# Key projection of a resampler attention: two f32 matmuls replaced by five one-pass matmuls on rounded and rest parts

## The edit

The context is loaded raw into two buffers (the 64-row part twice, into both halves of the partitions). ScalarE rounds it into `float32r` tiles, VectorE subtracts to get the rest, and the weights are split once in the same way. Keys are then the sum of five matmuls on rounded operands. The std row is split too, and is sent three times (rounded, rounded, rest) to rows 64 to 66 of a third operand, 39 transfers for an input. `sc` and `e` move into a buffer that is free in this block. Sending the rows is parted from the loads, at the same visits.

```diff
+    SPLIT_GROUP = {12: 0, 10: 1, 8: 2, 6: 3}
+    SEND_ROWS = {14: 0, 12: 1, 11: 2, 9: 3}
...
-        xT1, xT2 = sb("xT1", [P, 3, GROUP]), sb("xT2", [CL, 3, GROUP])
+        raw1, raw2 = sb("raw1", [P, 2, GROUP]), sb("raw2", [P, 2, GROUP])
+        xH, xL = sb("xH", [P, 2, GROUP], F32R), sb("xL", [P, 2, GROUP], F32R)
+        xHL = sb("xHL", [P, 2, GROUP], F32R)
+        xS = sb("xS", [ROWS, 3, GROUP], F32R)
...
                 def load_group(c, g):
                     w, n = c * 4 + g, size(g)
+                    if w >= 2:
+                        sp.wait_ge(x_hi, w - 1)
+                        sp.wait_ge(x_lo, w - 1)
+                    cols = slice(g * GROUP, g * GROUP + n)
+                    sp.dma_start(raw1[:, w % 2, 0:n], t["ctxT1"][c, :, cols]).then_inc(group_in[w % 2], 16)
+                    for i in range(2):
+                        sp.dma_start(raw2[i * DHEAD:(i + 1) * DHEAD, w % 2, 0:n],
+                                     t["ctxT2"][c, :, cols]).then_inc(group_in[w % 2], 16)
+
+                def send_rows(c, g):
+                    w, n = c * 4 + g, size(g)
                     done = w - 3
                     if done >= 0:
                         sp.wait_ge(projected, done // 4 * VISITS + min(done % 4 * 2 + 2, VISITS))
...
                     sp.wait_ge(rows_out, c + 1)
                     for i in range(-(-n // P)):
                         r = min(P, n - i * P)
-                        sp.dma_start(xT2[CL - 1:CL, w % 3, i * P:i * P + r],
-                                     std_rows[g * 4 + i:g * 4 + i + 1, c % 2, 0:r]).then_inc(group_in[w % 3], 16)
-
+                        for row, x in enumerate((0, 0, 1)):
+                            sp.dma_start(xS[DHEAD + row:DHEAD + row + 1, w % 3, i * P:i * P + r].bitcast(F32),
+                                         std_rows[g * 4 + i:g * 4 + i + 1, c % 2, x, 0:r].bitcast(F32)).then_inc(rows_in[w % 3], 16)
+
+                sp.wait_ge(bias_lo, 1)
+                for row, x in enumerate((0, 1, 0)):
+                    sp.dma_start(wS[DHEAD + row:DHEAD + row + 1, :].bitcast(F32), bias_parts[CL - 1:CL, x, :].bitcast(F32)).then_inc(bias_in, 16)
                 for v in range(3):
                     load_for_stats(0, v)
...
                 def project(c, p):
...
-                        nc.tensor.matmul(out, w1[:, dims], xT1[:, x, 0:n], start=True, stop=False)
-                        last = nc.tensor.matmul(out, w2[:, dims], xT2[:, x, 0:n], start=False, stop=True)
+                        hi, lo, low = xH[:, x % 2, 0:n], xL[:, x % 2, 0:n], xHL[:, x % 2, 0:n]
+                        nc.tensor.matmul(out, wH[:, dims], hi, start=True, stop=False)
+                        nc.tensor.matmul(out, wL[:, dims], hi, start=False, stop=False)
+                        nc.tensor.matmul(out, wH[:, dims], lo, start=False, stop=False)
+                        nc.tensor.matmul(out, wHH[:, dims], low, start=False, stop=False)
+                        last = nc.tensor.matmul(out, wS[:, dims], xS[:, x % 3, 0:n], start=False, stop=True)
...
+                def round_context(c, g):
...
+                    nc.scalar.copy(xH[:, w % 2, 0:n], raw1[:, w % 2, 0:n])
+                    nc.scalar.copy(xS[0:DHEAD, w % 3, 0:n], raw2[0:DHEAD, w % 2, 0:n])
+                    nc.scalar.copy(xHL[:, w % 2, 0:n], raw2[:, w % 2, 0:n]).then_inc(x_hi, 1)
...
+                def split_context(c, g):
+                    w, n = c * 4 + g, size(g)
+                    dve.wait_ge(x_hi, w + 1)
+                    nc.vector.tensor_tensor(xL[:, w % 2, 0:n], raw1[:, w % 2, 0:n], xH[:, w % 2, 0:n].bitcast(F32), ALU.subtract)
+                    low = xHL[DHEAD:P, w % 2, 0:n]
+                    nc.vector.tensor_tensor(low, raw2[DHEAD:P, w % 2, 0:n], low.bitcast(F32), ALU.subtract).then_inc(x_lo, 1)
```

More of the change, by code:

```diff
@@ L2493, in _ @@
                     last.then_inc(transposed, 1)
-DHEAD_SCALE = 64 ** -0.5
+DHEAD = 64
+DHEAD_SCALE = DHEAD ** -0.5
 def unit_rms_block(nc, m, q_tok, kv_tok, qT, klT, gk, H):
@@ L2564, in resampler_attention_block @@
     LOAD_GROUP = {14: 0, 12: 1, 11: 2, 9: 3}
+    SPLIT_GROUP = {12: 0, 10: 1, 8: 2, 6: 3}
+    SEND_ROWS = {14: 0, 12: 1, 11: 2, 9: 3}
+    ROWS = DHEAD + 3
+    F32R = mybir.dt.float32r
     with ctx:
@@ L2567, in resampler_attention_block @@
         ctok = sb("ctx_tok", [P, 8, 2, CT])
-        xT1, xT2 = sb("xT1", [P, 3, GROUP]), sb("xT2", [CL, 3, GROUP])
+        raw1, raw2 = sb("raw1", [P, 2, GROUP]), sb("raw2", [P, 2, GROUP])
+        xH, xL = sb("xH", [P, 2, GROUP], F32R), sb("xL", [P, 2, GROUP], F32R)
+        xHL = sb("xHL", [P, 2, GROUP], F32R)
+        xS = sb("xS", [ROWS, 3, GROUP], F32R)
+        wH, wL = sb("wH", [P, HD], F32R), sb("wL", [P, HD], F32R)
+        wHH, wS = sb("wHH", [P, HD], F32R), sb("wS", [ROWS, HD], F32R)
+        bias_parts = sb("bias_parts", [CL, 2, HD], F32R)
         stats, mv = sb("stats", [P, MT, 6]), sb("mv", [P, 4, MT, 2])
@@ L2571, in resampler_attention_block @@
         root = sb("std_and_rms", [P, 3, MT + MT * H])
-        std_rows = sb("std_rows", [MT, 2, P])
+        std_all = sb("std_all", [MT, P])
+        std_rows = sb("std_rows", [MT, 2, 2, P], F32R)
         rstd = sb("rstd", [P, 3, MT])
@@ L2580, in resampler_attention_block @@
         vl = sb("vl", [P, HD])
-        sc, e = sb("scaled", [P, 2, 2 * W]), sb("e", [P, 2, 2 * W])
+        sc, e = (m.xnT[:, n, :].rearrange("p (x n) -> p x n", x=2) for n in range(2))
         el = sb("e_latents", [P, W])
@@ L2597, in resampler_attention_block @@
         tok_in = [sem(f"tok_in{k}") for k in range(8)]
-        group_in = [sem(f"group_in{k}") for k in range(3)]
+        group_in = [sem(f"group_in{k}") for k in range(2)]
+        rows_in = [sem(f"rows_in{k}") for k in range(3)]
+        w_hi, w_lo, bias_hi, bias_lo, bias_in = (sem(x) for x in ("w_hi", "w_lo", "bias_hi", "bias_lo", "bias_in"))
+        x_hi, x_lo = sem("x_hi"), sem("x_lo")
+        rows_copied, rows_hi = sem("rows_copied"), sem("rows_hi")
         stats_done, var_parts, var_done = sem("stats_done"), sem("var_parts"), sem("var_done")
@@ L2657, in load_group @@
                         sp.wait_ge(projected, done // 4 * VISITS + min(done % 4 * 2 + 2, VISITS))
-                    cols = slice(g * GROUP, g * GROUP + n)
-                    sp.dma_start(xT1[:, w % 3, 0:n], t["ctxT1"][c, :, cols]).then_inc(group_in[w % 3], 16)
-                    sp.dma_start(xT2[0:CL - 1, w % 3, 0:n], t["ctxT2"][c, :, cols]).then_inc(group_in[w % 3], 16)
                     sp.wait_ge(rows_out, c + 1)
@@ L2676, in _ @@
                             load_group(c, g)
+                    for ahead, g in SEND_ROWS.items():
+                        c, v = at(k, ahead)
+                        if v == 0 and real(c):
+                            send_rows(c, g)
                     c, v = at(k, 6)
@@ L2715, in _ @@
                 pe.wait_ge(loaded, 16)
+                pe.wait_ge(w_lo, 1)
+                pe.wait_ge(bias_in, 48)
+                hold_waits(pe, m)
                 def scores(c, v):
@@ L2739, in project @@
                     w, (g, js) = c * VISITS + p, GROUPS_OF_SLOT[p]
-                    n, x = size(g), (c * 4 + g) % 3
-                    pe.wait_ge(group_in[x], group_count(c, g))
+                    n, x = size(g) + size(g) % 2, c * 4 + g
+                    pe.wait_ge(x_hi, x + 1)
+                    pe.wait_ge(x_lo, x + 1)
+                    pe.wait_ge(rows_in[x % 3], rows_count(c, g))
                     if w >= 2:
                         pe.wait_ge(keys_out, w - 1)
+                    hold_waits(pe, m)
                     for y, j in enumerate(js):
@@ L2746, in project, with rows_count @@
                         dims = slice(j * P, (j + 1) * P)
-                        nc.tensor.matmul(out, w1[:, dims], xT1[:, x, 0:n], start=True, stop=False)
-                        last = nc.tensor.matmul(out, w2[:, dims], xT2[:, x, 0:n], start=False, stop=True)
+                        hi, lo, low = xH[:, x % 2, 0:n], xL[:, x % 2, 0:n], xHL[:, x % 2, 0:n]
[4 more added lines that the diff above has]
+                        last = nc.tensor.matmul(out, wS[:, dims], xS[:, x % 3, 0:n], start=False, stop=True)
                     last.then_inc(projected, 1)
-                def group_count(c, g):
+                def rows_count(c, g):
                     w = c * 4 + g
-                    return sum(16 * (2 + -(-size(x % 4) // P)) for x in range(w % 3, w + 1, 3))
+                    return sum(16 * 3 * -(-size(x % 4) // P) for x in range(w % 3, w + 1, 3))
                 def norms(c, p):
@@ L2835, in _ @@
                 act.wait_ge(set_up, 6)
+                nc.scalar.copy(bias_parts[CL - 1:CL, 0, :], w2[CL - 1:CL, 0:HD]).then_inc(bias_hi, 1)
+                nc.scalar.copy(wH[:, :], w1[:, 0:HD])
+                nc.scalar.copy(wHH[0:DHEAD, :], w2[0:DHEAD, 0:HD])
+                nc.scalar.copy(wHH[DHEAD:P, :], w2[0:DHEAD, 0:HD]).then_inc(w_hi, 1)
+                def round_context(c, g):
```

(53 more changed lines are left out.)

## The program it belongs to

```python
def layernorm(x, g, b): ...
def rmsnorm(x, gamma):
    norm = jnp.sqrt(jnp.sum(x * x, axis=-1, keepdims=True)) * x.shape[-1] ** (-0.5)
    return x / jnp.maximum(norm, RMS_EPS) * gamma
# x: context (16, 1601, 192); latents (16, 64, 256); 4 heads of 64
# keys and values of the context:  layernorm(x) @ Wkv.T
# keys and values of the latents:  latents @ Wlkv.T
# queries and keys are brought to unit rms per head; softmax over
# the 1601 context rows (masked) and the 64 latent rows; then Wo and bo
```

## The kernel as it stood

| | us |
|---|---|
| time, median of 3 (5219.52 to 5234.64) | 5219.63 |
| profiled execution's own time | 5219.0 |
| its span | 5217.2 |
| stretch of the changed block with scores on TensorE (2047 to 2578) | 531 |
| TensorE busy in 2150 to 2250 | 100.00 of 100 |
| VectorE, ScalarE, GpSimd busy in the same | 43.62, 46.33, 7.31 |
| granted TensorE clock in the same, share of full | 1.00 |
| DMA share in the same | 0.39 |
| row transfers `xT<-std_rows` on SyncE's queue, 208 of them: shortest, median, longest | 0.517, 0.590, 1.426 |

### Profiler output for the unedited kernel

The page is one execution under the profiler, slowest core; times in us unless marked ns, Lnnn a source line. Parts: engine busy times, 40 slices in busy tenths (PEclk is TensorE's granted clock), DMA queues, the critical chain, the costliest instruction groups (busy, mean ns, idle before and its releaser), DMA issues. The chain is left out here.

```text
span 5217.2 us, 105214 instructions
## 1 busy us (share of the span) xinstructions
PE 4335.3 (83%) x41600; PEld 3396.4 (65%) x41676; DVE 3160.3 (61%) x5361; ACT 2315.9 (44%) x4075; POOL 1096.7 (21%) x813
## 2 busy tenths in 40 slices
PE   6999999999986337999977999998697999994167
PEld 4676767676753225888845788886485888884055
DVE  4777777777735664444343667765465667666833
ACT  2454545454523112444332666664334666662033
POOL 1334344444314420000030011100321011100022
PEclk9999999999987667999988999999798999997578
DMA  2111111111100003433100111110011111112075
GB/s 65 39 44 39 45 38 46 38 45 39 47 19 16 4 12 93 112 111 110 45 28 26 42 39 38 38 40 19 11 45 41 38 39 39 38 38 97 2 285 173
DMA packets 223148, 276.87 MB, mean 53 GB/s; under 512 B 34148, under 2 KB 192619, under 8 KB 221804
## 3 DMA queue, kind: packets, MB, share of 16 engines
q1 hardware_dynamic: 215820, 251.65, 16.3%
q0 software_dynamic: 6880, 18.85, 1.7%
HBM read 250.86 MB, written 29.88 MB: 54 GB/s over the span
## 5 line engine op out<-in xcount | busy, mean ns | idle before, releaser
L534 POOL TENSOR_TENSOR b_e_sum<-b_e_sum,b_e 128x1024 f32<-128x1024 f32 (+1 forms) x176 | 422.4, 2400 | 738.6 <-ACT b_e L740 738.6
L1247 DVE TENSOR_REDUCE b_max_parts<-b_maxima 128x4 f32<-128x1024 f32 (+1 forms) x448 | 497.7, 1111 | 112.0 <-PE b_maxima L1089 101.8
L839 DVE TENSOR_TENSOR b_eL<-b_e,b_eH 128x1024 fp32r<-128x1024 f32 (+1 forms) x208 | 446.0, 2144 | 120.5 <-ACT b_eH L743 119.1
L1216 ACT ACTIVATE b_e<-b_scores 128x1024 f32<-128x1024 f32 (+1 forms) x416 | 405.1, 1021 | 149.5 <-PE b_scores L1110 149.5
L740 ACT ACTIVATE b_e<-b_pair 128x1024 f32<-128x1024 f32 (+1 forms) x208 | 212.9, 1024 | 434.0 <-PE b_pair L603 434.0
L1259 DVE TENSOR_TENSOR b_e_of_both<-b_e 128x1024 f32<-128x1024 f32 x192 | 235.2, 1225 | 279.9 <-ACT b_e L1216 279.9
L792 DVE TENSOR_REDUCE b_max_parts<-b_pair 128x1 f32<-128x1024 f32 (+1 forms) x256 | 252.1, 987 | 209.9 <-PE b_pair L577 209.9
L603 PE MATMUL b_pair<-b_qH,b_kHX 128*128 128x512 f32 (+1 forms) x832 | 346.2, 416 | 5.0 <-DVE b_qS L807 2.6
L1062 PE MATMUL b_kv<-b_cX,b_w_hi 128*128 128x256 f32 (+1 forms) x896 | 260.4, 302 | 94.5 <-ACT b_values L1202 72.2
L1106 PE MATMUL b_scores<-b_q_of_pair,b_keys 32*128 32x128 f32 x6656 | 315.2, 301 | 8.8 <-ACT b_e L1216 7.5
L180 PE MATMUL b_proj<-w_out,feat_T 128*128 128x256 f32 (+1 forms) x528 | 144.2, 421 | 189.3 <-PEq L87 189.3
(11 more groups left out here) (542 smaller groups left out, 11724.1 us busy)
## 6 DMA issues: line engine op xcount, KB each, us to landing
b_raw<-in_ctx_tiles_dram SPq DMA_DIRECT2D x192, 256.0 KB, 2.8
b_raw<-in_ctx_tiles_dram SPq DMA_DIRECT2D x208, 224.0 KB, 2.5
b_w<-in_l_experts_dram SPq DMA_DIRECT2D x64, 384.0 KB, 10.8
b_ctx_for_stats<-in_ctok_dram SPq DMA_DIRECT2D x96, 193.0 KB, 2.5
b_ctx_tok<-in_ctok_dram SPq DMA_DIRECT2D x96, 192.0 KB, 2.7
b_xT<-in_ctxT_dram SPq DMA_DIRECT2D x48, 256.0 KB
slots_x<-zero_rows SPq DMA_DIRECT2D x94, 128.0 KB, 1.8
b_x_in<-slots_x SPq DMA_DIRECT2D x94, 128.0 KB, 2.9
```

Of the source, the lines that this page charges most:

```text
L534: nc.gpsimd.tensor_tensor(es[0:KT[n], u, :], es[0:KT[n], u, :], e[0:KT[n], s, :], ALU.add).then_inc(es_added, 1)
L839: nc.vector.tensor_tensor(eL[r, s, :], e[r, s, :], eH[r, s, :].bitcast(F32), ALU.subtract).then_inc(eL_ready, 1)
L1216: nc.scalar.activation(e[0:n, s, o, :].rearrange("p (c r n) -> p r c n", c=KD, r=PAIRS), Q[0:n, :, o, :, :], ACT.Exp).then_inc(exp_done, 1)
L1247: nc.vector.tensor_reduce(mx[:, half * 4:half * 4 + 4, (v + ahead) % VISITS], M[:, :, :].rearrange("p x (y n) -> p (x y) n", y=2)[:, :, 0: ...
```

## A guess before measuring

SyncE's queue was to become the block's limit at 38 us an input; 77 us over 16 inputs and some 8 us at the start, added to the kernel before, gave 5303 us, range 5235 to 5350.

## Timing with the edit

Change in run time: +2.2%.

The changed kernel takes 5346.99 us (median of 4, 5337.30 to 5350.52) against 5227.14 for the kernel before in the same comparison: a ratio of 1.0225 (95% interval 1.0199 to 1.0252), about 120 us slower. The profiled executions have spans of 5347.4 and 5217.2 us.

The account below looks back on a forecast made before the run.

Parts of the forecast that it names:

- The main cause: SyncE's queue: 39 small row transfers an input instead of 13, 38 us of issuing in all, make it the limit.
- Where TensorE waits: In the changed block, rows arrive late and TensorE waits before its key products, so its 60 us are not collected.
- The period: One input in the block: the queue's 38 us replace 33.2 us, 16 x (38 - 33.2) = 77 us more.
- The start: Block's start: first loads stand behind the bias rows, twelve row transfers ahead of the first product, some 8 us more.
- TensorE's gain: Key products of 512 keys: five matmuls near 1.1 us against 1.72, 0.6 us less in 96 visits, some 60 us.
- ScalarE and VectorE called harmless: In the changed block, rounding on ScalarE and subtracting on VectorE land on engines that are under half busy.
- The rival: SyncE's small transfers issue in 0.45 us or less, TensorE's 60 us come through less the start: about 5170 us; faster 0.13.

## Review

### Why the prediction was right, and which of its steps were off

The forecast was 5303 us in a range of 5235 to 5350, slower (its terms add up to 5304); 5347.0 lies at the upper end of it.

**The main cause, right.** The forecast was that sending each input's std row (the standard deviations of its context rows) three times, in 39 small transfers instead of 13, would fill SyncE's queue and make it the limit. That is what sets the changed kernel's time. The queue's waits fell from 105 us in 250 to under 5. The kernel before, with nothing but 39 row transfers for an input instead of 13, went from 5227.7 to 5298.9 us. The changed kernel with its three rows packed into one transfer, so 13 again, went from 5347.0 to 5285.2. The old kernel with 39 transfers took 37.5 us an input, and with 4 x 0.57 us for the doubled loads of the 64-row part that gives 39.8; the changed kernel measured 39.9.

**Where TensorE waits, half right.** It was to be ahead of the key products. There it waited 51.8 us in the block (13.6 of them once, at its start), but 58.8 us ahead of the products for the keys' squared norms, for VectorE, which reads the old norms only after its subtraction. With the norms read ahead of the subtraction that second wait went away, the one ahead of the key products grew (in 475 us from 24.5 to 58.1), and the time stayed (5341.1 us): as long as the queue is full, the place of the wait doesn't matter.

**The period, close, with two slips that cancel.** The queue's sum was put at 38 us an input and measured 39.9; most of that is the row transfer, which took 0.67 us on average and not the 0.63 of a burst of four (39 x 0.04 = 1.6 us). The period before was put at 33.2 us (531 / 16), but the 531 us hold 15 full periods and a short last one; from mark to mark it is 34.6. Both slips are of one sign, so the difference hardly changed: 77 us forecast, 80.3 measured over 15 inputs. That is luck.

**The start, mis-sized: 8 us forecast, 32.5 measured.** From the block's first act to the first input's `rk` (the reciprocal of its keys' rms) it takes 80.7 us instead of 48.2. The forecast counted one burst of transfers and the bias rows. The trace has 5.1 us from the block's first issue to the first load for the statistics (0.4 before): 2.1 until ScalarE, which waits for GpSimd's last memset there, starts to round the bias row, 1 for rounding and subtracting it, 1.9 for its three transfers. With the rows packed three to a transfer the start is 64.9 us, 15.8 less, and the old kernel with 39 transfers has 67.2, 19.0 more than with 13; so the bursts of all the groups of the first inputs cost some 16 to 19 us, not one burst of them. The rest, some 9 to 12 us, no run takes apart. Of the 44 us between the forecast and the measured time, by the profiles 24.5 are this term, some 15 lie outside the block, and some 5 in the periods and the end.

**TensorE's gain, right in kind, mis-sized.** Put at 0.6 us for a product of 512 keys; five matmuls 0.23 us apart, with a longer one at the head, take 1.24 us (2409.70 to 2410.94) against 1.72, so 0.48 us, 46 us in 96 visits and not 60. The other 16 visits, with the 65-row groups, were left out; there the five take longer than the two, 1.11 us for both halves (2382.30 to 2383.41) against 0.84 (2104.04 to 2104.88), some 4 us back. So 42 us, or 39 in 15 inputs, in which the work at full clock fell by an estimated 38. The Trainium skill (FP8 and Floating Point Precision, TensorE Precision Notes) gives true f32 as four passes through the array. The trace agrees: 0.86 us for an f32 product of 512 columns, 0.23 for a one-pass one.

**ScalarE and VectorE called harmless as they are under half busy: a step that failed,** though the queue hid it. Rounding on ScalarE and subtracting on VectorE stand in a chain with the scores and the norms within a single visit (one pass of the loop). With the rows packed, reading the norms ahead of the subtraction alone brought 5285.2 down to 5246.8 us, 38 us. With 39 transfers it brought 6, within the spread. A busy share says nothing about the order in which two engines wait for each other.

**The rival's price was wrong.** It was said that if the transfers were cheap the time would be about 5170. With 13 packed ones it is 5285, and with the norms' wait gone too 5246.8, still 1.0042 (1.0027 to 1.0057) of the kernel before. The estimated 40 us that the products save there are taken back by 24 us of idle time in 15 inputs, now for the subtraction itself (19.8 us in 475), and 14 us of lower clock (0.95 against 0.98); the start adds 14 us.

**The clock, not in the forecast.** It fell from 0.98 to 0.91 over the 15 inputs, an estimated 36 us, about as much as the new products save. After a wait of 3.93 us at the norms TensorE worked at its lower level for some 6 us (granted clock 0.50 in 2399 to 2405), and what it did there took 3.2 us longer than at the full one (norms 0.88, pooling 1.37, scores 0.91), so that wait cost nearly twice its length. After one of 1.76 us it stayed at the full level. The length alone does not tell, though: after three of the 14 waits at the norms, of 3.79 us each, the norm products were still near full speed (1.02 us for eight), and in the kernel with packed rows and the norms read first, waits of 1.65 us were followed once by the full level and once by the lower.

What stays open: why 11 us of the profiled difference lie behind the block, in code that is the same. The six kernels other than the one before all have 2593.0 to 2601.0 us there against its 2587.1, and one of them differs from it only in the row transfers (2593.8). Part of it can be the run: the profiled one of the kernel before took 5219.0 us, 8 below its median, and its runs range from 5211.5 to 5236.6.

### What to carry to other kernels

Cost a change on the queue that issues its transfers, too: count the transfers of one period, multiply by the time that one holds the queue, and compare with the period, for a transfer of 512 bytes can hold it longer than one of 192 KB. Where several short rows go to neighbouring partitions, lay them out in the source so that one transfer takes them all. When work moves from the limiting engine to two engines that have room, draw the chain of waits of one visit with the new work in it, and try it behind whatever the limiting engine waits for: here that gained 38 us, and rounding and subtracting a visit earlier lost 32 again.

### What the runs showed of the hardware

- A transfer of one row of 512 bytes within SBUF held SyncE's queue 0.59 us (median of 208 before and of 624 after), in bursts of twelve 0.62 to 0.71 us with the gaps (0.67 on average over all bursts of 2085 to 2560 in the changed kernel); a load of 193 KB held it 0.33 to 0.47 us, and one transfer of three rows 0.70. The Trainium skill (DMA: Bandwidth & Descriptors, Issuing engines are not separate DMA queues) says that spreading transfers over several engines saves only the time to initiate them, "usually small relative to the DMA itself"; no run here spreads them. On the size the measurement decides: initiating held the queue for nearly the whole 39.9 us period, with a DMA share of 0.36.
- Eight norm products took 0.95 us at a granted clock of 1.00 and 1.83 at 0.50, right after an idle time of 3.93 us; pooling's eight 1.56 and 2.93.
- VectorE subtracted 128x512 with a `float32r` result in 0.69 us, and ScalarE rounded it in 0.61. A `float32r` matmul took 0.23 us for 512 columns, whether 67 or 128 rows deep.
